# Ten embedding tables as five one-hot pairs, half of table 0 by lookup, and a new order of the late work

## What was changed

- The pair of tables 1 and 7 comes first, and table 0 comes last (group 5). Table 0 is multiplied only for samples 256 to 511, with 256-column one-hot matrices and matmuls; for samples 0 to 255 it is a fourth fetch in passes 0 and 5.
- The first six table pieces are split without the copy of the high part to PSUM: VectorE subtracts from SBUF. The low parts follow the first one-hot matrices, and the first one-hot matrix is made in two halves with a semaphore of its own.
- GpSimd's first fetch waits for the row numbers in memory and not for VectorE. Half of a memset of `pairs` moves to VectorE.
- All copies of the one-hot results to `features_t` are ScalarE's; the first piece no longer waits for VectorE's copy.
- From `products(2)` on, the three orders are new: `turn_pass` and `products` change places, layer 1 of tile 2 moves ahead of `products(6)`, `layer2(2)` moves ahead of the last pass, and `products(8)` stands directly ahead of layer 1 of tile 3.

The diff is cut to its core (semaphore declarations, buffer widths and the counts waited for are left out).

```diff
--- before.py
+++ after.py
@@ -20,8 +20,10 @@
...
-HOT_GROUPS = ((0,), (2, 3), (1, 7), (13, 16), (19, 21), (23, 25))
-GROUP_PARTS = (10, 10, 8, 8, 8, 8)
+HOT_GROUPS = ((1, 7), (2, 3), (13, 16), (19, 21), (23, 25), (0,))
+GROUP_PARTS = (8, 10, 8, 8, 8, 10)
+LATE = 256
 HOT = tuple(i for group in HOT_GROUPS for i in group)
@@ -33,7 +35,7 @@
...
     if g == 0:
-        return ((0, 2), (2, 4), (6, 4))
+        return ((0, 2), (2, 2), (4, 4))
     return tuple((c, min(PIECE_PARTS, GROUP_PARTS[g] - c)) for c in range(0, GROUP_PARTS[g], PIECE_PARTS))
@@ -48,13 +50,16 @@
...
 PASSES = 1 + UNITS_PER_TILE
-GATHERS = SINGLE + UNITS_PER_TILE * GROUPS
-TURN_BEHIND = {(1, 4): 0, (1, 9): 1, (2, 3): 2, (2, 7): 3, (3, 3): 4, (3, 7): 5, (4, 3): 6, (4, 7): 7, (5, 3): 8, (5, 7): 9}
-LOW_BEHIND = ((0, 1), (0, 3), (0, 5), (0, 7), (0, 9), (1, 0), (1, 2), (1, 4), (1, 5), (1, 7), (1, 9), (2, 0), (2, 2), (2, 5), (2, 7), (3, 0), (3, 2), (3, 5), (3, 7), (4, 0), (4, 2), (4, 5), (4, 7), (5, 0), (5, 2))
+GATHERS = 1 + SINGLE + UNITS_PER_TILE * GROUPS
+TURN_BEHIND = {(1, 1): 0, (1, 5): 1, (1, 9): 2, (2, 3): 3, (2, 7): 4, (3, 3): 5, (3, 7): 6, (4, 3): 7, (4, 7): 8, (5, 9): 9}
+LOW_BEHIND = ((0, 0), (0, 0), (0, 1), (0, 2), (0, 3), (0, 4), (0, 7), (1, 0), (1, 2), (1, 3), (1, 4), (1, 6), (1, 7), (1, 8), (2, 0), (2, 2), (2, 5), (2, 7), (3, 0), (3, 2), (3, 5), (3, 7), (4, 0), (4, 2), (4, 5), (4, 7), (5, 3))
+DIRECT = 6
...
@@ -199,17 +206,20 @@
...
+        def early(p):
+            return p // PASSES * P < LATE
...
-            return SINGLE if p % PASSES == 0 else GROUPS
+            return SINGLE + early(p) if p % PASSES == 0 else GROUPS
...
-            return SINGLE if p % PASSES == 0 else GROUPS * TOGETHER
+            return SINGLE + early(p) if p % PASSES == 0 else GROUPS * TOGETHER
...
             first, size = samples_of(p)
-            at = first_gathered if size == P else first_gathered + SINGLE
+            at = first_gathered - early(p) if size == P else first_gathered + SINGLE
             return features_t[:, first // 2:(first + size) // 2, at:at + tables_of(p), :]
...
@@ -240,7 +250,10 @@
...
-            return row_ids[:, int(GROUP_PARTS[g] != GROUP_PARTS[-1]), c:c + 1]
+            return row_ids[:, int(GROUP_PARTS[g] == max(GROUP_PARTS)), c:c + 1]
+        def first_sample(g):
+            return LATE if g == n_groups - 1 else 0
...
@@ -352,31 +365,41 @@
...
                 nc.gpsimd.memset(ident[:, :], 0.0).then_inc(ident_zeroed, 1)
-                for kind, parts in enumerate((GROUP_PARTS[-1], max(GROUP_PARTS))):
+                for kind, parts in enumerate((min(GROUP_PARTS), max(GROUP_PARTS))):
                     nc.gpsimd.iota(row_ids[:, kind, 0:parts], pattern=[[1, parts]], base=0, channel_multiplier=parts,
...
                 nc.gpsimd.memset(features_t[:, batch // 4:, FEATURES:SLOTS, :], 0.0).then_inc(slots_zeroed, 1)
-                nc.gpsimd.memset(pairs[:, :, 1, :, :], 0.0).then_inc(pairs_zeroed, 1)
+                nc.gpsimd.memset(pairs[:, 1, 1, :, :], 0.0).then_inc(pairs_zeroed, 1)
                 for t in range(tiles):
-                    pool.wait_ge(rows_found, 1 + min(t, 1))
+                    if t > 0:
+                        pool.wait_ge(rows_found, 2)
                     for h in range(PASSES):
...
                         for m in range(gathers_of(p)):
-                            at = m if h == 0 else SINGLE + (h - 1) * GROUPS + m
+                            at = m + (not early(p)) if h == 0 else 1 + SINGLE + (h - 1) * GROUPS + m
+                            if (p, m) == (0, 0):
+                                pool.wait_ge(first_ids_in, 16)
+                                found = ids_sb[:, 1, 0:1]
+                            else:
+                                if (p, m) == (0, 1):
+                                    pool.wait_ge(rows_found, 1)
+                                found = row_at[:, t, at:at + 1]
                             pool.indirect_dma_start(rows[:, p % rows_ring, m, :], None, gathered_tables,
-                                                    bass.IndirectOffsetOnAxis(ap=row_at[:, t, at:at + 1], axis=0)
+                                                    bass.IndirectOffsetOnAxis(ap=found, axis=0)
                                                     ).then_inc(last_rows_in if t == tiles - 1 and at == GATHERS - 1
...
                 act.dma_start(hot_ids_sb[:, 0, 0:1, :], hot_ids[:, 0:1, :]).then_inc(hot_ids_in[0], 16)
+                act.dma_start(hot_ids_sb[:, 0, 1:2, :], hot_ids[:, 1:2, :]).then_inc(second_hot_ids_in, 16)
@@ -397,7 +420,9 @@
...
                     for q in these:
-                        if q >= 2:
+                        if q < DIRECT:
+                            continue
+                        if q >= DIRECT + 2:
@@ -407,34 +432,42 @@
...
                     act.wait_ge(part_used, parts_through(g, GROUP_PARTS[g] - 1))
-                    for first, end in ((0, BLOCK), (BLOCK, batch)) if g == n_groups - 1 else ((0, batch),):
-                        for t in range(1 if g == n_groups - 1 else len(HOT_GROUPS[g])):
-                            act.copy(features_t[:, first // 2:end // 2, 1 + hot_table(g, t), :],
-                                     hot_bank(g, t)[:, first:end].rearrange("p (b two) -> p b two", two=2)).then_inc(hot_placed, 1)
+                    first = first_sample(g)
+                    for t in range(len(HOT_GROUPS[g])):
+                        act.copy(features_t[:, first // 2:batch // 2, 1 + hot_table(g, t), :],
+                                 hot_bank(g, t)[:, first:batch].rearrange("p (b two) -> p b two", two=2)).then_inc(hot_placed, 1)
...
                     split([q])
-                split(pieces_of(1)[0:2])
+                split(pieces_of(1)[0:1])
+                split(pieces_of(1)[1:2])
                 split(pieces_of(1)[2:4])
                 place_hot(0)
+                place_pass(turn_in[1, 1])
                 split(pieces_of(1)[4:])
                 split(pieces_of(2)[:2])
-                place_pass(turn_in[1, 4])
+                place_pass(turn_in[1, 5])
                 split(pieces_of(2)[2:])
...
                 split(pieces_of(3)[:2])
-                for g in range(2, n_groups):
-                    place_hot(g - 1)
-                    if g + 1 < n_groups:
-                        split(pieces_of(g + 1)[2:])
-                    if (g, 3) in turn_in:
-                        place_pass(turn_in[g, 3])
-                    if g + 2 < n_groups:
-                        split(pieces_of(g + 2)[:2])
-                    if g == n_groups - 1:
-                        place_hot(g)
-                    place_pass(turn_in[g, 7])
+                place_hot(1)
+                split(pieces_of(3)[2:])
+                place_pass(turn_in[2, 3])
+                split(pieces_of(4)[:2])
+                place_pass(turn_in[2, 7])
+                place_hot(2)
+                split(pieces_of(4)[2:])
+                place_pass(turn_in[3, 3])
+                split(pieces_of(5)[:2])
+                place_pass(turn_in[3, 7])
+                place_hot(3)
+                split(pieces_of(5)[2:])
+                place_pass(turn_in[4, 3])
+                place_pass(turn_in[4, 7])
+                place_hot(4)
+                place_hot(5)
+                place_pass(turn_in[5, 9])
@@ -456,30 +489,30 @@
...
                 act.wait_ge(weights_in, 16 * n_other_loads)
-                act.wait_ge(pairs_zeroed, 1)
+                act.wait_ge(pairs_zeroed, 2)
                 pairs_of_act(0)
...
                 place_pass(PASSES * 2)
+                pairs_of_act(2)
                 place_pass(pass_of(8))
-                pairs_of_act(2)
                 place_pass(pass_of(9))
...
                 layer1_relu(0, layer1_at)
+                pairs_of_act(4, (0,))
                 place_pass(pass_of(10))
-                pairs_of_act(4)
                 place_pass(pass_of(11))
+                pairs_of_act(4, (1,))
+                pairs_of_act(5)
                 layer1_relu(1, layer1_at)
                 place_pass(PASSES * 3)
-                pairs_of_act(5, (0,))
                 place_pass(pass_of(12))
                 place_pass(pass_of(13))
-                pairs_of_act(5, (1,))
-                pairs_of_act(6, (0,))
+                layer1_relu(2, layer1_at)
                 place_pass(pass_of(14))
-                pairs_of_act(6, (1,))
+                pairs_of_act(6)
                 pairs_of_act(7, (0,))
                 place_last_pass()
-                layer1_relu(2, layer1_at)
+                pairs_of_act(7, (1,))
                 pairs_of_act(8)
@@ -489,6 +522,7 @@
...
                 nc.vector.memset(ones[:, :], 1.0).then_inc(ones_made, 1)
+                nc.vector.memset(pairs[:, 0, 1, :, :], 0.0).then_inc(pairs_zeroed, 1)
                 dve.wait_ge(first_ids_in, 16)
@@ -501,12 +535,16 @@
...
-                    dve.wait_ge(hi_banked, q + 1)
+                    if q < DIRECT:
```

(85 more changed lines are left out.)

## The computation

```python
e = jnp.stack([tbl_0[ids[:, 0]], ..., tbl_25[ids[:, 25]]], axis=1)          # (512, 26, 128)
combined = jnp.concatenate([dense_features[:, None, :], e], axis=1)         # (512, 27, 128)
interactions = jnp.einsum('bfd,bgd->bfg', combined, combined)
iu, ju = jnp.triu_indices(27, k=1)
z = jnp.concatenate([dense_features, interactions[:, iu, ju]], axis=1)      # 128 + 351
h = jnp.concatenate([z, dense_features], axis=1)                            # 607
h = jnp.maximum(h @ W_top1 + b_top1, 0.0)                                   # 512
h = jnp.maximum(h @ W_top2 + b_top2, 0.0)                                   # 256
y = h @ W_top3                                                              # 1
```

## The kernel as it stood

| | before |
|---|---|
| time, median of 3 runs | 137.22 us (136.47 to 137.88) |
| profiled execution: time, span | 137.28 us, 135.7 us |
| PE, PEld busy | 106.5 us (79%), 84.1 us (62%) |
| DVE, ACT, POOL busy | 77.3 us, 62.3 us, 64.4 us |
| the chain that ended last, by engine | PE 70%, issue 18%, DVE 6%, ACT 3%, DMA 2% |
| PE busy from 15 to 30 us | 15.0 of 15 us |
| PE busy from 30 to 50 us | 7.3 of 20 us |
| PE busy from 80 to 90 us | 5.3 of 10 us |
| PE busy from 100 to 110 us | 10.0 of 10 us |

### Its profile

One profiled execution on the slowest core, in us unless ns is written; L12 is line 12 of the kernel. 1 busy time (PEld: TensorE's weight loads), 2 busy tenths in 40 slices (PEclk: granted clock), 3 DMA queues, 4 the chain that ended last, 5 costly groups with the idle time before them and its releaser, 6 DMA issues.

```text
span 135.7 us, 2523 instructions
## 1 busy us (share of the span) xinstructions
PE 106.5 (79%) x927; PEld 84.1 (62%) x927; DVE 77.3 (57%) x181; ACT 62.3 (46%) x168; POOL 64.4 (47%) x70
## 2 busy tenths in 40 slices
PE   5897999992335139999989622696899999999992
PEld 2363787770121127888668522595799998898880
DVE  4799999973023028999873200275691806887401
ACT  3789563591000009977051300265666547558220
POOL 8787887777777707877648778008000000000000
PEclk9999999998555556999999995559999999999999
DMA  3999979998621840212223112001100000000000
GB/s 99 313 368 355 322 199 354 373 364 250 193 57 40 243 145 19 58 48 70 66 73 81 45 52 58 19 5 39 24 0 25 0 6 21 2 5 0 0 0 1
DMA packets 8972, 14.90 MB, mean 110 GB/s; under 512 B 2340, under 2 KB 3904, under 8 KB 8832
## 3 DMA queue, kind: packets, MB, share of 16 engines
q1 hardware_dynamic: 6896, 10.68, 23.4%
q0 software_dynamic: 1920, 3.94, 10.8%
q10 hardware_dynamic: 144, 0.13, 0.3%
HBM read 14.47 MB, written 0.00 MB: 107 GB/s over the span
## 4 chain that ended last, share of the span: by engine, by line
PE 70%; issue 18%; DVE 6%; ACT 3%; DMA 2%; SPq 0%; DVEq 0%; ACTq 0%
PE gram_ps L694 17%; PE gram_ps L696 16%; PE gram_ps L639 15%; PE layer_ps L647 8%; PE layer_ps L668 6%; PE turn_ps L606 5%; DVE one_hot L519 3%; DVE table_lo L508 2%; DMA table_sb<-in_hot_tables 2%; PE turn_ps L647 1%; ACT hidden_t L456 1%; ACT pairs L443 1%; PE gram_ps L647 1%; PE layer_ps L677 0%; ACT features_t L383 0%
## 5 line engine op out<-in xcount | busy, mean ns | idle before, releaser
L372 POOL DMA_INDIRECT rows<-in_gathered_tables,row_at x60 | 61.5, 1026 | 29.9 <-issue 17.3
L694 PE MATMUL gram_ps<-one_hot,table_hi 128*128 128x512 f32 x94 | 40.4, 430 | 7.7 <-issue 6.6
L519 DVE TENSOR_SCALAR one_hot<-hot_ids_sb,row_ids 128x1024 fp32r<-128x1024 int16 (+1 forms) x52 | 35.0, 708 | 17.9 <-issue 16.5
L696 PE MATMUL gram_ps<-one_hot,table_lo 128*128 128x512 f32 x94 | 38.7, 412 | 4.3 <-issue 4.2
L548 DVE COPY pairs<-gram_ps 27x128 f32<-27x128 f32 (+3 forms) x76 | 19.7, 259 | 24.4 <-PE gram_ps L639 23.4
L694 PEld LDWEIGHTS gram_ps<-one_hot,table_hi 128*128 128x128 f32 x94 | 18.8, 200 | 18.8 <-issue 13.7
L639 PE MATMUL gram_ps<-features_t 128*59 128x54 f32 x512 | 21.3, 233 | 8.9 <-issue 8.7
L639 PEld LDWEIGHTS gram_ps<-features_t 128*59 128x59 f32 x512 | 19.0, 146 | 11.7 <-issue 11.1
L443 ACT COPY pairs<-gram_ps 27x128 f32<-27x128 f32 (+3 forms) x68 | 15.9, 233 | 18.9 <-PE gram_ps L639 18.2
L696 PEld LDWEIGHTS gram_ps<-one_hot,table_lo 128*128 128x128 f32 x94 | 18.8, 200 | 7.7 <-issue 4.7
L383 ACT COPY features_t<-turn_ps 128x384 f32<-128x384 f32 x19 | 9.0, 491 | 28.6 <-remote 27.0
(11 more groups left out here) (42 smaller groups left out, 29.8 us busy)
## 6 DMA issues: line engine op xcount, KB each, us to landing
table_sb<-in_hot_tables SPq DMA_DIRECT2D x22, 256.0 KB
hot_ids_sb<-in_hot_ids SPq DMA_DIRECT2D x5, 256.0 KB
w_pairs_sb<-in_w_pairs SPq DMA_DIRECT2D x1, 1024.0 KB
rows<-in_gathered_tables,row_at POOLq DMA_INDIRECT x60, 2.5
w_dense_sb<-in_w_dense SPq DMA_DIRECT2D x1, 512.0 KB
w_sb<-in_w SPq DMA_DIRECT2D x1, 512.0 KB
table_sb<-in_hot_tables SPq DMA_DIRECT2D x3, 128.0 KB, 2.2
dense_sb<-in_dense_f SPq DMA_DIRECT2D x1, 256.0 KB
```

What stands on the lines that cost most here:

```text
L372: pool.indirect_dma_start(rows[:, p % rows_ring, m, :], None, gathered_tables, bass.IndirectOffsetOnAxis(ap=row_at[:, t, at:at + 1], axis= ...
L519: nc.vector.tensor_scalar(one_hot_at(g, c)[:, 0:size, :], hot_ids_sb[:, g % ids_ring, 0:size, :], row_id(g, c), None, ALU.is_equal).then_i ...
L694: nc.tensor.matmul(hot_bank(g, t), piece_columns(table_hi, q, c), one_hot_at(g, c)[:, t, :], start=(c == 0), stop=False)
L696: last = nc.tensor.matmul(hot_bank(g, t), piece_columns(table_lo, q, c), one_hot_at(g, c)[:, t, :], start=False, stop=(c == GROUP_PARTS[g] ...
```

## Measured

New time over old: 1.047, so slower.

The new kernel takes 144.9 us, median of 10 runs (143.0 to 147.4), where the kernel before takes 137.82 us beside it (136.5 to 138.6): 1.047 times as long, 95% interval 1.041 to 1.053. That is 4.7% slower, and the time lies outside the predicted range of 132.3 to 139.8 us.

The account below looks back on a forecast made before the run. The prediction took TensorE to bound the kernel nearly everywhere, with VectorE leading only at the start. Its terms summed as 137.2 - 2.1 - 0.3 - 0.5 + 2.2 = 136.5 us, range 132.3 to 139.8 us.

Parts of the forecast that it names:

- two more transposes (0.2 us): One-hot part on TensorE: two added transposes cost about 0.2 us, set against 2.3 us saved on table 0's matmuls.
- the copies and the fold uncovered, for 2.2 us: Late work: layer 2 of tile 2 no longer covers copies and fold before layer 1 of tile 3; 2.2 us loss.
- TensorE sets the end nearly everywhere: Whole kernel: the chain of waits is 70% TensorE and 18% issue; only at the start does VectorE lead.
- 2.1 us of matmul columns: Table 0's 20 matmuls at 256 instead of 512 columns: 2.3 us go, less about 0.2 us for transposes.
- 0.3 us of a wait: Ahead of the first products: the wait for the split copy goes, perhaps 0.3 us gained.
- 0.5 us at the start: Start, paced by VectorE: about 1 us left near 30 us, perhaps absorbed by the starved stretch; counted as 0.5 us gained.
- TensorE starves on issue until about 51 us, whatever VectorE has ready: Stretch after about 30 us: TensorE starves on issue, each step costing up to 2.2 us, until about 51 us.
- a matter of time or of work: End of the stretch to about 51 us: if set by time, not work, the 1 us gained at the start is absorbed.
- shift to the worse, to 140 us: Starved stretches at 30 to 50 and 80 to 90 us: the shift opposite to the faster case would give 140 us.
- The start: First one-hot work: the pair first feeds 32 matmuls about 2 us earlier; about 1 us should be left near 30 us.

## Review

### Why the prediction was wrong

The main cause of the measured 4.7% is double, two added fetches and the new order of the late work, and each half was shown by putting it back. With both put back the kernel took 0.993 times the time before.

**The two added fetches, 2.9% (4.0 us).** The prediction gave them no term at all: it counted two more transposes (0.2 us) and did not name the fetches that feed them. In the new kernel half of table 0 is looked up and no longer multiplied, which takes ten matmul pairs to half width and adds two indirect fetches to the 60. With the late order put back, the kernel took 1.022 times the time before; with the two fetches gone as well, 0.993 times. The intervals (1.012 to 1.032, 0.988 to 0.998) leave 1.8 to 4.0%, the medians over all runs give 2.1%, and the two profiled executions are 2.9 us apart, so it is not shown that the fetches cost more than their own 2.5 us. Each one keeps GpSimd for 1.25 us, and the first piece of products, the first work behind the one-hot part, comes through just behind GpSimd's last long run of fetches: in the kernel before the run ends at 84.8 us and the piece at 87.3 us, in the new kernel at 87.8 and 90.1 us. In the six traced kernels with 60 or 62 fetches the piece was through 1.0 to 4.0 us behind the run, but 7.0 to 16.4 us behind the one-hot part. So that point follows the fetches and not the one-hot matmuls.

**The order of the late work, 2.5% (3.4 us; 3.1% by the medians over all runs).** The prediction said that moving layer 2 of tile 2 ahead of the last products would leave the copies and the fold uncovered, for 2.2 us. The mechanism was right: TensorE waited 2.32 us there, and with that one move put back the kernel was 1.5% (2.0 us) faster. The term was a little small: the whole late order put back gave 3.4 us. The sum held only the last stretch, and neither the copies of pairs by ScalarE that now stand ahead of the last pass's placement nor TensorE's clock; but the difference to 2.2 us is within the intervals. In the new kernel's trace the clock was granted at half (1.2 of 2.4 GHz) for 6.8 us from 132 us on, and sixteen matmuls of layer 1 took 3.62 us. In the new kernel with the transposes where they stood before, the same wait of 2.32 us passed at full clock, the sixteen took 1.95 us, and the time from the last products to the store was 9.8 us in place of 12.6 us. So the low clock cost 2.7 us in that one execution, which was 1.8 us longer than the median; how many of the others had it is not shown. With layer 2 of tile 2 alone put back the low level came too, for 3.4 us.

**The step that failed most: that TensorE sets the end nearly everywhere, so that 2.1 us of matmul columns, 0.3 us of a wait and 0.5 us at the start come off.** TensorE's busy share misled. The work saved lies ahead of a stretch whose end is not TensorE's. The plainest proof: with the transposes put back behind the parts where they stood before, the one-hot part ended 8.4 us sooner (74.5 against 82.9 us) and the time stayed the same, 144.35 against 144.9 us. Of the gains forecast for the one-hot part (2.1 + 0.3 + 0.5 us, or 2.1%) 0.7% showed once the fetches and the late order were out of the way, and nothing by the medians over all runs (138.47 against 138.54 us).

**That TensorE starves on issue until about 51 us, whatever VectorE has ready, was right for the kernel before, and was not followed to its end.** The prediction asked whether the end is a matter of time or of work and let 0.5 us come off all the same. That this stretch and the one at 77 to 87 us might shift to the worse, to 140 us, it named as a chance, without a cause. The runs answer it: with the fetches cut to nine of 20 passes, the kernel before took 118.8 us in place of 137.3 us, and the stretches after 50 us were gone, with TensorE busy for 20.0 of 20 us from 50 to 70 us. While GpSimd fetches, TensorE's increments can come out long after the matmuls (23.9 us for the third pass), and its instructions can go at one per 0.7 us. It is not so all the time: the kernel before had TensorE busy for 15.0 of 15 us from 15 to 30 us, with GpSimd fetching. The stretches that remained with nine passes ended at 44.8 us, while the fetches ended at 39.5 us. So the later fetches kept the first piece of products from coming through before 87.3 us (75.9 us without them), and the change added two.

On what holds the increments back, the Trainium skill offers two readings. "Runtime: NRT & Kernel Launch", section Instruction fetch mechanics, says that each engine's instructions come in blocks of 16 KiB through a DMA queue of their own; by this rule the stretches would stand at fixed places of TensorE's list. The page of the kernel before has seven packets on one instruction queue, 0.11 MB or 16 KB each, but with the same list and fewer fetches the late stretches vanished, so it is not the list alone. "NOTIFIC — the notification-queue block", section 7.1, says that the block which collects the trace's records holds back its producers rather than lose a record inside; no run here shows whether that is what TensorE meets, and it stays open, as does whether GpSimd's instructions or their transfers are the trigger, since the cut took away both.

**The early holes** (TensorE idle from 26.3 to 34.3 us and from 52.4 to 56.8 us in the new kernel) were not foreseen. The first one follows from ScalarE's order: the copy of pass 1 now stands ahead of the split of the third group's tables, and its increment came 10 us late (transposed at 20.75 us, copied at 30.81 us), so the low parts, VectorE's list behind them, and TensorE stopped in turn. With the transposes and that copy moved back the hole was gone, and the time was the same, since TensorE then stood in the later stretch, up to GpSimd's rest at 87.0 us and beyond (first piece through at 90.9 us).

**The start** went as said: the pair first gave TensorE its 32nd matmul at 13.8 us, where the kernel before reached the same number at 15.5 us. But with the later fetches cut in both kernels the new one-hot part ended only 0.9 us sooner (72.3 against 73.2 us, one profiled execution each), where the prediction had 2.9 us come off in all.

### What to carry to other kernels

Before pricing saved work on the busiest engine, find what ends each starved stretch: follow the late increments (when did the producer run, when did the waiter start), lay them beside the work and the rests of every other engine, and test by leaving that work out. Here work was moved from the busiest engine to GpSimd, whose fetches set the release though it was busy for 47% of the span only, and the move was a loss. And when a piece of independent work stands between a result and its use, price the whole chain of copies on both engines that it covers, before it is moved.

### What was not expected of the hardware

- An engine's increments can reach the waiting engine long after its instruction ran: 23.9 us for a transpose in the kernel before, 28.2 us in the new one, the later ones then in a burst within 1 us. What holds them back is open.
- Indirect fetches were all that had to be cut for 13% of the time: 33 of 60 less took the kernel from 137.3 to 118.8 us, although GpSimd's busy time is 47% of the span and TensorE's 79%.
- Two fetches of 1.25 us each on an engine busy for less than half of the span cost at least about their own time: 4.0 us by the ratios, 2.9 us in the profiled executions.
- The same idle time of 2.3 us was followed by 6.8 us at half clock in one kernel (2.7 us lost) and by full clock in a kernel that differs only far ahead of it.
